# One graph kernel: counts run ahead, the last chunks of products held back, and the tail's steps reordered

## The edit

The counts of a group no longer belong to the same slot. Twelve extra groups of counts are made in slots 40, 44, ..., 84, where the plan leaves room for 24 matmuls of products in place of 36; a slot without counts (from 92 on) has room for 42. Chunks 5 and 6 are held: their products start at slot 92 and are added straight into the accumulator banks of the tail. The other chunks may take a destination block before its node work is done, as long as its counts are there. The one-hots of the counts get a second buffer, and to make room for it the scratch of the software DMA is set to 8192. The last group's sum, relu and matmul run tile by tile, and its last gather has 5 rows. The tail's steps for blocks 23 and 24 are written out in a new order with few products between them, biases are the first matmul of a sum instead of the last, and chunk 5 is the first of the outputs.

```diff
+LATER = 4
+ROOM = [FILL + 6, FILL, FILL - 12]
+EXTRA_FROM, EXTRA_EACH, EXTRAS = 40, 4, 12
+def counted_in():
+    found, at = [], 0
+    for u in range(GROUPS):
+        n = 2 if u >= EXTRA_FROM and (u - EXTRA_FROM) % EXTRA_EACH == 0 and u < EXTRA_FROM + EXTRAS * EXTRA_EACH else 1
+        found.append(list(range(at, min(at + n, GROUPS))))
+        at = min(at + n, GROUPS)
+    return found
+HOLD_FROM = COUNT_SLOT[GROUPS - 1] + 1
+HELD = (5, 6)
 def plan():
-        room = FILL
-        while room >= PARTS:
+        room = ROOM[len(COUNTED[u])]
+        held = sorted(((d, b) for d, b in left if d // ZONES in HELD and u >= HOLD_FROM
+                       and NODE_SLOT[b] + READY <= u), key=lambda p: p[::-1])[:room // PARTS]
+        fill[u] += [(None, pair) for pair in held]
+        left -= set(held)
+        room -= PARTS * len(held)
+        while room >= PARTS and u < GROUPS - 1:
             if not todo:
-                there = {c: sorted((d, b) for d, b in left if d in zones(c)
-                                   and max(NODE_SLOT[d], NODE_SLOT[b]) + READY <= u) for c in range(CHUNKS)}
+                there = {c: sorted((d, b) for d, b in left if d in zones(c) and c not in HELD
+                                   and NODE_SLOT[b] + READY <= u and NODE_SLOT[d] + READY <= u + 1 + LATER
+                                   and COUNT_SLOT[last_group(d)] < u) for c in range(CHUNKS)}
...
-        mv = edge.take(GROUP * CCOLS // 2, F16).rearrange("p (j c) -> p j c", j=GROUP)
+        mv = edge.take(GROUP * CCOLS, F16).rearrange("p (g j c) -> p g j c", g=2, j=GROUP)
...
         def gather(pool, u):
             for j in range(GROUP):
                 t = u * GROUP + j
-                pool.indirect_dma_start(gathered_tile(u, j), None, x, bass.IndirectOffsetOnAxis(idx[:, t:t + 1], 0))\
-                    .then_inc(gathered[u % RING], 16)
+                n = min(P, EDGES - t * P)
+                pool.indirect_dma_start(gathered_tile(u, j)[0:n, :], None, x,
+                                        bass.IndirectOffsetOnAxis(idx[0:n, t:t + 1], 0))\
+                    .then_inc(gathered[u % RING] if u < GROUPS - 1 else end_rows[j], 16)
...
             for u in range(GROUPS):
-                counts(u, (0, 1))
+                for v in COUNTED[u][:1]:
+                    counts(v, (0, 1))
                 if u:
                     sums(u - 1)
-                counts(u, (2, 3))
+                for v in COUNTED[u][:1]:
+                    counts(v, (2, 3))
                 node_pe_counts(pe, u)
+                for v in COUNTED[u][1:]:
+                    counts(v, (0, 1))
+                    counts(v, (2, 3))
...
+                    for j in range(GROUP):
+                        dve.wait_ge(end_rows[j], 16)
+                        nc.vector.tensor_tensor(gathered_tile(u, j), psE[:, j * D:(j + 1) * D], gathered_tile(u, j),
+                                                ALU.add).then_inc(end_sum, 1)
...
-        SHARES = (3, 6, 5, 8, 3, 9)
+        ORDER = [5, 0, 1, 2, 3, 4, 6]
+        HELD_EARLY = (5, 0, 1, 6)
         def late_pe(pe):
...
+            pe.wait_ge(lo_done, LAST - 1)
+            node_y(pe, LAST - 1)
+            pe.wait_ge(added, GROUPS)
+            pe.wait_ge(copied, TILES)
+            node_z(pe, LAST)
+            some(3, LAST - 1)
+            node_y(pe, LAST)
+            some(1, LAST - 1)
+            node_turn(pe, LAST - 1)
+            some(2, LAST - 1)
+            node_out1(pe, LAST - 1)
+            some(3, LAST - 1)
+            node_turn(pe, LAST)
+            some(2, LAST - 1)
+            node_out1(pe, LAST)
+            some(5, LAST)
             pe.wait_ge(lo_done, BLOCKS)
-            for c in range(CHUNKS):
-                if c > 1 and by_chunk[c]:
-                    add_pairs(by_chunk[c])
-                add_pairs([(d, LAST) for d in zones(c)]).then_inc(acc_done, 1)
+            for c in ORDER:
+                add_pairs(pe, rest_of[c] + [(d, LAST) for d in zones(c)]).then_inc(acc_done, 1)
...
-    nc = bacc.Bacc("TRN2", target_bir_lowering=False, num_devices=1)
+    nc = bacc.Bacc("TRN2", target_bir_lowering=False, num_devices=1, dynamic_dma_scratch_size=8192)
```

More of the change, by code:

```diff
@@ L79, in end @@
         self.d0, self.d1 = min(d for d, _ in pairs), max(d for d, _ in pairs) + 1
+        if slot is not None:
+            self.evict_slot = min(max(slot + 1, NODE_SLOT[self.d1 - 1] + READY), GROUPS)
         assert sorted({d for d, _ in pairs}) == list(range(self.d0, self.d1))
@@ L84 @@
 LEAST = 12
+LATER = 4
[8 more added lines that the diff above has]
+    return found
+COUNTED = counted_in()
+COUNT_SLOT = {v: u for u, vs in enumerate(COUNTED) for v in vs}
+HOLD_FROM = COUNT_SLOT[GROUPS - 1] + 1
+HELD = (5, 6)
 def plan():
@@ L111, in plan @@
     if todo:
-        now.end(now.pairs[:-len(todo)], GROUPS - 1)
+        now.end(now.pairs[:-len(todo)], GROUPS - 2)
     return sums, fill, left | set(todo)
@@ L118 @@
 for s in SUMS:
-    EVICT.setdefault(min(s.end_slot + 1, GROUPS), []).append(s)
+    EVICT.setdefault(s.evict_slot, []).append(s)
 OWN = 4
@@ L132, in homes @@
         for c, b in itertools.product(range(CHUNKS - 1), range(BLOCKS)):
-            if (b, c) in taken or any((d, b) in LEFT for d in zones(c)):
+            if c in HELD or (b, c) in taken or any((d, b) in LEFT for d in zones(c)):
                 continue
@@ L356, in gnn_kernel @@
         sum_done = sem("sum_done")
+        end_rows = [sem(f"end_rows{j}") for j in range(GROUP)]
+        end_sum = sem("end_sum")
+        end_msg = sem("end_msg")
         msg_done = sem("msg_done")
@@ L579, in node_relu, with node_y @@
             ins.then_inc(r_done, 1)
-        def node_y(pe, q):
+        def node_y(pe, q, parts=True):
             _, psY = node_banks(q)
-            pe.wait_ge(r_done, q + 1)
             if 0 < q < BLOCKS - 1:
                 pe.wait_ge(res_done, q)
+                if parts:
+                    pe.wait_ge(rest_done, q)
+            nc.tensor.matmul(psY[:, 0:D], brow[:, 3, :], brow[:, 0, :], start=True, stop=False)
+            pe.wait_ge(r_done, q + 1)
             for h in range(HALVES):
-                nc.tensor.matmul(psY[:, 0:D], rT[:, h, :], wm2[:, h, :], start=(h == 0), stop=False)
-            nc.tensor.matmul(psY[:, 0:D], brow[:, 2, :], brow[:, 0, :], start=False, stop=True).then_inc(y_done, 1)
+                mm = nc.tensor.matmul(psY[:, 0:D], rT[:, h, :], wm2[:, h, :], start=False, stop=(h == HALVES - 1))
+            mm.then_inc(y_done, 1)
         def node_moments(dve, q):
@@ L812, in products, with acc, free, add_pairs @@
             return mm
+        def acc(c):
+            return bank(ACC_BANK[c])
+        LAST = BLOCKS - 1
+        opened = set()
+        def free(pe, c):
+            if c < 2:
+                pe.wait_ge(evicted[c], sum(s.bank == c for s in SUMS))
+            elif c == 2:
+                pe.wait_ge(x1T_done, BLOCKS - 1)
+            elif c == 3:
+                pe.wait_ge(res_done, BLOCKS - 1)
+                pe.wait_ge(rest_done, BLOCKS - 1)
+            elif c == 4:
+                pe.wait_ge(x1T_done, BLOCKS)
+            else:
+                pe.wait_ge(copied, TILES)
+        def add_pairs(pe, pairs):
+            for d, b in pairs:
+                c = d // ZONES
+                if c not in opened:
+                    free(pe, c)
+                mm = products(acc(c), d, b, c not in opened, (d, b) == (zones(c)[-1], LAST))
+                opened.add(c)
+            return mm
         def edges_pe(pe):
@@ L829, in sums @@
                     pe.wait_ge(added, v)
-                pe.wait_ge(msg_done, v + 1)
+                if v < GROUPS - 1:
+                    pe.wait_ge(msg_done, v + 1)
                 for j in range(GROUP):
+                    if v == GROUPS - 1:
+                        pe.wait_ge(end_msg, j + 1)
                     mm = nc.tensor.matmul(psP, gathered_tile(v, j), od[:, v % 2, j, :],
@@ L855, in fill @@
                 for s, (d, b) in FILLERS[u]:
+                    if s is None:
+                        pe.wait_ge(lo_done, b + 1)
+                        add_pairs(pe, [(d, b)])
+                        continue
                     if (d, b) == s.pairs[0]:
@@ L931, in edges_dve @@
             pieces = norms_dve(dve)
-            one_hots(0)
+            for v in COUNTED[0]:
+                one_hots(v)
             windows(0)
@@ L939, in edges_dve @@
                 dve.wait_ge(e_done, u + 1)
-                dve.wait_ge(gathered[u % RING], 16 * GROUP * (u // RING + 1))
-                nc.vector.tensor_tensor(gathered_rows(u), psE.rearrange("p (b e) -> p b e", b=2),
-                                        gathered_rows(u), ALU.add).then_inc(sum_done, 1)
+                if u < GROUPS - 1:
+                    dve.wait_ge(gathered[u % RING], 16 * GROUP * (u // RING + 1))
+                    nc.vector.tensor_tensor(gathered_rows(u), psE.rearrange("p (b e) -> p b e", b=2),
```

(166 more changed lines are left out.)

34 lines of the change are left out of this document (17 added, 17 removed).

## The program it belongs to

```python
# x: 3125 nodes x 128, edges: 53125 (src, dst), sorted by dst, with 16 features each
e = (edge_attr @ We1 + be1) @ We2 + be2
msg = relu(e + x[src])
pooled = segment_sum(msg, dst)
h = (1 + eps) * x + pooled
h = relu(bn(h @ Wm1 + bm1)) @ Wm2 + bm2
x1 = layernorm(x + bn(h))
aggr = segment_sum(x1[src], dst)
out = layernorm(x1 + x1 @ W1.T + b1 + aggr @ W2.T + b2)
```

## The kernel as it stood

| | |
|---|---|
| median of three runs | 589.29 us |
| the profiled execution, its time | 586.26 us |
| its span | 584.5 us |
| busy PE / PEld / DVE / ACT / POOL | 492.3 / 395.4 / 407.1 / 327.8 / 409.6 us |
| the gathers, L776: 416 of them, busy | 329.7 + 78.9 us |
| count matmuls, L847 and L850: busy, all 104 groups | 141.2 + 87.3 us |
| one-hots for the counts, L899, L909 and L915 (L915 also makes the windows): busy | 79.3 + 109.4 + 32.2 us |
| copies of the counts, L965: busy | 197.0 us |
| granted clock of TensorE, 100 to 250, 290 to 400 and 500 to 530 us | 0.76, 0.85, 1.00 |

### Profiler output for the unedited kernel

One profiled execution on the slowest core, in us unless ns is written; L12 is line 12 of the kernel. 1 busy time (PEld: TensorE's weight loads), 2 busy tenths in 40 slices (PEclk: granted clock), 3 DMA queues, 4 the chain that ended last, 5 costly groups with the idle time before them and its releaser, 6 DMA issues.

```text
span 584.5 us, 14427 instructions
## 1 busy us (share of the span) xinstructions
PE 492.3 (84%) x4288; PEld 395.4 (68%) x4288; DVE 407.1 (70%) x1712; ACT 327.8 (56%) x814; POOL 409.6 (70%) x423
## 2 busy tenths in 40 slices
PE   1299999998998888787877998898998988988991
PEld 0167677776776676566755876685777876867891
DVE  4697767768778867577776677767667777676353
ACT  1276666647656656455655565555555656564325
POOL 6777777777777777777777777777777777776000
PEclk9999999999567885598987888986987997899996
DMA  7623332333323332232333333232332333332003
GB/s 240 160 76 93 77 87 77 87 79 87 93 75 84 82 87 70 78 92 70 88 82 84 81 86 79 76 86 72 79 90 74 85 81 79 86 79 60 1 20 93
DMA packets 74337, 49.05 MB, mean 84 GB/s; under 512 B 53464, under 2 KB 67214, under 8 KB 74126
## 3 DMA queue, kind: packets, MB, share of 16 engines
q0 software_dynamic: 13312, 27.29, 16.6%
q1 hardware_dynamic: 60941, 20.77, 14.4%
HBM read 36.18 MB, written 1.60 MB: 65 GB/s over the span
## 4 chain that ended last, share of the span: by engine, by line
POOL 46%; PE 23%; issue 17%; DVE 8%; DMA 2%; ACT 1%; SPq 1%; DVEq 0%; ACTq 0%
POOL work L776 43%; PE ps L832 6%; PE ps L810 6%; PE ps L847 4%; POOL AT L776 3%; DVE work L909 2%; PE ps L567 1%; DMA work<-in_x,idx 1%; PE ps L822 1%; PE ps L636 1%; PE ps L587 1%; DMA bases<-in_first 1%; DVE work L941 1%; DVE work L899 1%; ACT work L1125 1%
## 5 line engine op out<-in xcount | busy, mean ns | idle before, releaser
L776 POOL DMA_INDIRECT work<-in_x,idx x336 | 329.7, 981 | 103.6 <-issue 101.5
L965 ACT CAST AT<-ps 128x350 f32 x416 | 197.0, 474 | 101.2 <-PE ps L850 63.6
L847 PE MATMUL ps<-work 128*128 128x350 f16 x416 | 141.2, 381 | 18.8 <-ACT AT L965 10.8
L909 DVE TENSOR_SCALAR work<-work 128x350 f16<-128x350 f16 x416 | 109.4, 319 | 22.4 <-PE ps L847 22.0
L832 PE MATMUL ps<-work 128*128 128x39 f32 x672 | 111.3, 323 | 7.2 <-issue 7.1
L832 PEld LDWEIGHTS ps<-work 128*128 128x128 f32 x672 | 104.0, 236 | 16.8 <-issue 11.2
L810 PE MATMUL ps<-AT 128*128 128x128 bf16 (+1 forms) x1575 | 111.5, 232 | 0.0
L941 DVE TENSOR_TENSOR work<-ps,work 128x512 f32<-128x512 f32 x84 | 57.9, 689 | 72.4 <-DMA work<-in_x,idx 72.1
L810 PEld LDWEIGHTS ps<-AT 128*128 128x128 f16 (+1 forms) x1575 | 103.2, 106 | 0.5
L847 PEld LDWEIGHTS ps<-work 128*128 128x128 f16 x416 | 55.9, 134 | 60.9 <-ACT AT L965 33.5
L776 POOL DMA_INDIRECT AT<-in_x,idx x80 | 78.9, 986 | 24.4 <-issue 23.8
(11 more groups left out here) (118 smaller groups left out, 463.8 us busy)
## 6 DMA issues: line engine op xcount, KB each, us to landing
work<-work SPq DMA_DIRECT2D x312, 32.0 KB
work<-in_x,idx POOLq DMA_INDIRECT x336
work<-in_efT SPq DMA_DIRECT2D x52, 64.0 KB
hT<-in_xT SPq DMA_DIRECT2D x1, 1600.0 KB, 11.3
xb<-in_x SPq DMA_DIRECT2D x25, 64.0 KB, 2.3
out<-work SPq DMA_DIRECT2D x6, 256.0 KB
AT<-in_x,idx POOLq DMA_INDIRECT x80
AT<-in_rows SPq DMA_DIRECT2D x1, 512.0 KB, 4.0
```

The costliest lines, as they stand in the source:

```text
L776: pool.indirect_dma_start(gathered_tile(u, j), None, x, bass.IndirectOffsetOnAxis(idx[:, t:t + 1], 0))\
L847: nc.tensor.matmul(psA[j % 2], own[j], mv[:, j, :], start=True, stop=False, skip_group_check=True).then_inc(mv_used, 1)
L909: nc.vector.tensor_scalar(mv[:, j, :], iota[:, 0:CCOLS], m_key[:, t:t + 1], None, ALU.is_equal).then_inc(mv_done, 1)
L965: nc.scalar.copy(AT[:, :, bass.ds(base[j], CWIN)], psA[j % 2].rearrange("p (a w) -> p a w", w=CWIN)).then_inc(copied, 1)
```

## Forecast, written ahead of the run

Gathers were taken to bound the kernel up to 538.4 us; with the body's length kept and the tail ending 10.2 us earlier, the median becomes about 579.5 us, range 575 to 587.

## On the chip

The kernel now needs 3.7% more time.

The kernel got slower: 609.75 us against 589.14 us (four runs of each), 1.037 times the time of before (95% interval 1.034 to 1.040). The profiled execution has a span of 608.1 us against 584.5, 23.6 us more. Of all runs told here one, at 616.77 us and with a lower granted clock than the other runs of its kernel, was a slow one, and it is in no median and no ratio.

The account below looks back on a forecast made before the run.

Parts of the forecast that it names:

- The body is bound by the gathers: Body, up to 538.4 us: gathers issue one after another, 0.3 us between; 415 of 416 stay as they are.
- An extra group costs 2.2 us of TensorE and 2 us each of VectorE and ScalarE: Body, slots with extra counts: this cost, against some 1 us for 12 products fewer, is absorbed; the body keeps its length.
- Three slots of catching up follow: Body, behind each extra group: four gathers take 5 us, buffers are four groups deep, and three slots make up the delay.
- The tail: Behind the last addition: block 24 ready at 551, first output near 551.5, sixth near 562.5, end near 574.3, 10.2 us earlier.
- 127 pairs were left before, 75 to 95 would be after: Tail products: 102 pairs in the burst plus 25 ahead before; after, some 70 of them in the burst, 12 us.
- The strongest way to the other side: Body gathers: halved scratch or later TensorE lengthens each by 0.04 us, 17 us in all, time 596 us; slower 0.07.

## Review

### Why the prediction was wrong

The main cause of the slowdown is a ring of waits in the twelve slots that count two groups. TensorE's extra count matmuls need an accumulator bank that ScalarE empties only behind its relu; the relu needs VectorE's sum, and that stands behind the extra one-hots, while the next group's features stand behind the extra matmuls. In all twelve slots the first extra matmul started 0.25 to 0.30 us behind the copy that empties its bank, after 27.3 us of idle time in all. With ScalarE's eight copies put ahead of the relu, and all work kept, the kernel took 591.08 us against 584.24 us before, 1.011 times, where the whole change has 1.037. Some 2.6 of the 3.7% are that order of one engine's queue. The other 1.1% were not taken apart.

- *The body is bound by the gathers, and the change leaves these as they are.* Right on the gathers: one takes 981 ns in the mean in both traces, also with the smaller scratch. But GpSimd's waits for TensorE went from 1.2 us (four waits, not the two that were counted) to 36.3 us, and between 215 and 500 us VectorE's waits for gathered rows went from 64.4 to 1.6 us. The body was bound by the gathers only as long as the others kept up.
- *An extra group costs 2.2 us of TensorE and 2 us each of VectorE and ScalarE, less 1 us of products, and the ring (buffers for the gathered rows of four groups) and three slots of catching up swallow it.* This is the step that failed: the body's price was put at 0 us and was 30.9. It took work for time. Four slots grew from 20.7 to 23.8 us, 34.4 us in eleven rounds. Narrower extra one-hots (8.5 us less of VectorE), or narrower extra matmuls and copies (some 9 us less of TensorE and 11 of ScalarE), moved the ratio only to 1.034 and 1.035, and leaving the products out of these slots gave 1.047. So it was mostly not the summed busy times that set the length, though these cuts took out only a part of them.
- *Three slots of catching up follow.* There was little to catch up with. With plain loads in place of the gathers the kernel before ran four slots in 18.5 us instead of 20.7, so 2.2 us in four slots were free. A ring of buffers evens out a late slot; here it didn't take an extra 5.3 us (3.1 and the 2.2 of slack) that return in every round. That is a second, smaller part of the same step: with the ring of waits gone, four slots still take 22.2 us. Where that rest comes from stays open. Waits that are still longer there than before: VectorE for the node layers' second product between 215 and 500 us (26.5 us; 3.6 before, 11.7 without the extra counts, 37.0 in the whole change), and ScalarE's relu, which now starts 1.6 to 5.7 us behind the sum because the copies are ahead of it.
- *The tail: block 24 ready 7 us behind the last addition, first output 0.5 us later, the end 10.2 us earlier in all.* The mechanism was right for block 24 and the first output. Block 24 was ready after 7.3 us (575.70 to 582.96) against 9.4, and the first output came 0.9 us behind that instead of 7.4. From the end of the last gather to the end of the kernel the gain is 7.5 us, not 10.2. The outputs lost 2.4 of it: they took 13.4 us from the first to the sixth, 11.0 before, with 2.4 us of VectorE's waits for TensorE's products, so TensorE held them back. And the last addition came 6.0 us behind the last gather instead of 6.2, where 1 us less was expected.
- *127 pairs were left before, 75 to 95 would be after.* The plans leave 137 and 101. The 306 matmuls of the chain that ended last were taken for the whole burst of before; the timeline has 336 in it, 112 pairs. After the change the burst is 255 matmuls, 85 pairs, in 14.7 us, still 0.17 us a pair, where 70 pairs and 12 us were put down.
- *The strongest way to the other side: each gather 0.04 us longer, by the smaller scratch or a later TensorE.* The sign would have been right, and one of its two causes too: TensorE was later. It showed as 17 waits of up to 5.3 us, not as longer gathers; the scratch had no part, since without the extra counts the kernel with that scratch took 1.002 times the time of before.

The profile of before had a warning: TensorE was busy 84% of the span. A change that puts a second unit of work into one slot has to be read along each engine's queue, not by the sums of busy times. TensorE's granted clock doesn't explain the loss: the changed kernel's runs had 0.80 to 0.83, and with the extra counts left out the kernel had 0.81 to 0.85 and took 584 to 587 us.

The Trainium skill, "Perfetto Trace Analysis", section "Per-instruction lifecycle: what the profiler-reported window actually captures", says that a semaphore wait falls outside the window that the profiler reports. The trace agrees: in one slot with extra counts TensorE stands idle from 478.08 to 480.57 us between two matmuls, and the busy times hold nothing of it. The same page, section "DMA Instruction — SWDGE (GPSIMD)", says that the reported end of such a DMA is when its descriptors are written, not when the data is there. That agrees too: in the trace of before, the last gather ends at 538.43 us and VectorE's sum, which waits for it, starts at 541.08.

### What to carry to other kernels

Before a second unit of work goes into a slot, write down for each engine what stands ahead of it and behind it, and look for a way around: here matmul, copy, relu, sum, one-hots, and back to the features behind the matmul. With two accumulator banks, the third use of a bank waits for a copy that may stand far back in another queue; put the copies that free banks ahead of anything that waits for a third engine. And measure the slack of the engines that aren't the bottleneck by taking the bottleneck away: their busy share says much less than one run with cheap loads. When an operation is made small to test whether its work matters, read in the trace how much of its time is gone: a one-hot cut from 350 columns to one kept two thirds of its time.

### What the runs showed of the hardware

- An indirect gather's time on GpSimd didn't hang on its rows: the last one, with 5 rows, took 0.98 us and the one ahead of it, with 128, took 0.95. In the kernel before, the last one had 128 rows and took 1.08 us, where the median of all is 0.94, so no saving shows from cutting its rows.
- Setting the scratch of the software DMA to 8192 left the mean of the gathers at 981 ns (980 without the extra counts), and without the extra counts the kernel took 1.002 times the time of before.
- Narrow operations kept a good part of their time. A one-hot on VectorE took 209 ns with 1 column and 318 with 350; ScalarE's copy took 172 ns with 14 columns and 474 with 350; TensorE's count matmul took 186 ns with 14 columns and 394 with 350.
- The releaser that the profile names can be another than the true one. 27.2 us of TensorE's waits were put down to VectorE's one-hots, and went when only ScalarE's order was changed.
